# A grouped convolution computed with its taps stationary in four array tiles, then turned

**Profiler page.** One profiled execution on the slowest core, in us unless ns is written; L12 is line 12 of the kernel. 1 busy time (PEld: TensorE's weight loads), 2 busy tenths in 40 slices (PEclk: granted clock), 3 DMA queues, 4 the chain that ended last, 5 costly groups with the idle time before them and its releaser, 6 DMA issues.

```text
span 292.9 us, 5293 instructions
## 1 busy us (share of the span) xinstructions
PE 263.4 (90%) x1989; PEld 212.4 (73%) x1989; DVE 94.5 (32%) x179; ACT 105.0 (36%) x187; POOL 87.2 (30%) x78
## 2 busy tenths in 40 slices
PE   2919999999999999999999999999999999897540
PEld 1408888988887888887898789779977897684110
DVE  1435348326322532243233522252216221010010
ACT  5511212311552176117611662157314741232330
POOL 4000000032015600670057004720463035404782
PEclk9995899999999999999999999999999999999875
DMA  6539541543147614741564345444364325535363
GB/s 212 208 124 225 151 195 36 131 141 92 34 112 161 117 30 125 154 100 35 142 116 111 61 107 106 145 72 107 87 156 79 78 47 140 97 82 114 90 72 38
DMA packets 39070, 32.43 MB, mean 111 GB/s; under 512 B 5514, under 2 KB 35082, under 8 KB 38546
## 3 DMA queue, kind: packets, MB, share of 16 engines
q1 hardware_dynamic: 32914, 23.88, 29.3%
q0 software_dynamic: 6144, 8.39, 17.7%
HBM read 15.20 MB, written 12.86 MB: 96 GB/s over the span
## 4 chain that ended last, share of the span: by engine, by line
PE 85%; DMA 6%; issue 2%; POOL 1%; DVE 1%; ACT 1%; POOLq 1%; SPq 0%; ACTq 0%; DVEq 0%
PE ps_a L694 15%; PE ps_b L707 11%; PE ps_b L709 10%; PE ps_b L708 10%; PE ps_up L729 6%; PE ps_a L707 6%; PE ps_a L662 6%; PE ps_a L708 5%; PE ps_a L709 5%; PE ps_dn L744 4%; DMA kern_tab<-kern 3%; PE ps_b L702 2%; POOL out_t L310 1%; DMA gat<-ztab,index 1%; DMA ztab<-z 1%
## 5 line engine op out<-in xcount | busy, mean ns | idle before, releaser
L310 POOL DMA_INDIRECT out_t<-oT,isc x28 | 44.5, 1589 | 101.3 <-ACT oT L413 94.9
L301 POOL DMA_INDIRECT gat<-ztab,index x32 | 31.4, 981 | 79.0 <-issue 77.8
L694 PEld LDWEIGHTS ps_a<-pb,x1p 128*128 128x128 f32 x384 | 44.6, 192 | 3.4 <-issue 2.8
L694 PE MATMUL ps_a<-pb,x1p 128*128 128x128 f32 x384 | 46.3, 277 | 0.0
L707 PE MATMUL ps_a<-y_h,dw_h 128*128 128x256 f32 x128 | 37.4, 292 | 0.0
L709 PE MATMUL ps_a<-y_h,dw_l 128*128 128x256 f32 x128 | 35.9, 280 | 0.0
L708 PE MATMUL ps_a<-y_l,dw_h 128*128 128x256 f32 x128 | 35.9, 280 | 0.0
L407 ACT ACTIVATE act<-ps_up 128x512 f32<-128x512 f32 x56 | 28.9, 604 | 13.4 <-PE ps_up L729 13.4
L384 ACT CAST y_h<-yf 128x512 fp32r<-128x512 f32 x16 | 9.9, 620 | 61.1 <-DVE yf L500 47.2
L707 PE MATMUL ps_b<-Wt_h,y_h 128*128 128x512 f32 x60 | 25.7, 429 | 1.2 <-DVE x L562 0.8
L562 DVE TENSOR_TENSOR x<-ps_b,xr 128x512 f32<-128x512 f32 x15 | 10.4, 692 | 47.9 <-PE ps_b L709 47.9
(11 more groups left out here) (112 smaller groups left out, 351.7 us busy)
## 6 DMA issues: line engine op xcount, KB each, us to landing
xs<-in_x SPq DMA_DIRECT2D x16, 256.0 KB, 3.7
x1p<-x SPq DMA_DIRECT2D x64, 64.0 KB, 2.2
ztab<-z SPq DMA_DIRECT2D x16, 256.0 KB, 2.6
out_t<-x1T SPq DMA_DIRECT2D x16, 256.0 KB, 3.1
stage_w<-in_down SPq DMA_DIRECT2D x1, 1024.0 KB, 7.0
stage_w<-in_Wt SPq DMA_DIRECT2D x1, 1024.0 KB, 8.9
stage_w<-in_up SPq DMA_DIRECT2D x1, 1024.0 KB, 7.9
conv_bias<-ctx_b_tab SPq DMA_DIRECT2D x1, 1024.0 KB, 4.8
```

The source lines that it names most:

```text
L301: pool.indirect_dma_start(out=gat[:, t, :], out_offset=None, in_=ztab[odd], in_offset=bass.IndirectOffsetOnAxis(ap=ig[:, t:t + 1], axis=0) ...
L310: pool.indirect_dma_start(out=out.rearrange("l (c t) -> (l c) t", t=TN), out_offset=bass.IndirectOffsetOnAxis(ap=index[:, t:t + 1], axis=0 ...
L694: last = mm(bank[:, P * b:P * b + P], x1p[:, BG * g + b, k:k + M], Bp("W3")[:, P * k:P * k + P], start=k == 0, stop=k == TAPB - 1)
```

**Old kernel.**

| What | Before |
|---|---|
| Median of 3 runs | 294.65 us |
| Profiled execution, own time | 294.79 us |
| Its span | 292.9 us |
| TensorE (PE) busy | 263.4 us, 90% |
| DVE, ACT, POOL busy | 94.5, 105.0, 87.2 us |
| PE on the chain that ended last | 85% |
| Granted TensorE clock, mean | 0.961 |
| Convolution, L694 | 384 records, 46.3 us |
| Turns of x1, L702, one stretch of four | 0.60 us |
| x1p copy, 64 KB, issue to landing | 2.2 us |
| ztab store, 256 KB, issue to landing | 2.6 us |

**Reference program.**

```python
# layer 0: per-sample channel mixing, then a linear layer with routed low-rank terms
h = gelu(gelu(cond @ W0 + b0) @ W1 + b1); att = softmax(h @ W2 + b2)
y = einsum('boi,bih->boh', einsum('bk,koi->boi', att, weight), x) + (att @ bias_k)[:, :, None]
coeffs = softmax(mean over channels of y @ Wq.T @ keys.T / sqrt(128))
x1 = x + y @ W_org.T + einsum('be,bser,ero->bso', coeffs, einsum('bsi,eir->bser', y, lora_down), lora_up)
# layer 1: convolution with 9 taps, 4 groups of 8 channels, and a bias per sample and channel
z = conv1d(x1, w, pad=4, groups=4) + (cond @ c_weight.T)[:, :, None] + side[None, :, None]
# then 16 heads over 32 permuted positions each
t = z[..., perm].reshape(-1, 16, 32)
out = x1 + (gelu(t @ up) @ down).reshape(..., 512)[..., inverse of perm]
```

**Patch.** The stationary operand is now a 64x64 block of taps (16 output channels by 4 phases, from 16 input channels by 4 phases), and x1p streams with 512 columns, four samples at once. The two halves of the channels (i) take the row halves of the array, the two halves of the samples (h) its column halves, so that a chunk has 12 products in four tiles instead of 24 of 128x128 with 128 columns. They are issued in one place. z now comes out with channels on the partitions: its bias is one number per partition and sample, added by DVE into a new buffer zc; eight TensorE transposes turn zc, ACT copies it into z, and one DMA stores both groups. The bias table comes from small products in the setup and not from a broadcast load. The banks used are ps_up0 to 3, and the place of the work in the order of TensorE and ACT changes.

```diff
@@ -39,7 +39,8 @@
 SCORE_SCALE = 1.0 / (C * float(KD) ** 0.5)
 assert NCH % 2 == 0 and NG == 2 and NL == 2
 TAPB = 3
-
+CP = C // 2
+NB = CB // 2
...
-        conv_bias = sb("conv_bias", [P, B * C])
+        conv_bias = sb("conv_bias", [P, 2, NCH * NB])
+        cw_rep, side_rep = sb("cw_rep", [P, 2, PH, CP]), sb("side_rep", [1, 2, PH, CP])
+        taps = sb("taps", [P, TAPB, PH, CP])
...
+        zc = sb("zc", [P, 2, NB, M])
...
-            def store_z(j, g, odd):
-
-                if g == 0:
-                    for t in range(HT):
-                        before(sp, s_g[t], 16 * (j - 1))
-                cols = slice(P * g, P * g + P)
-                sp.wait_ge(s_zf, NG * j + g + 1)
-                sp.dma_start(ztab[odd][:, cols].rearrange("(m r) t -> m r t", r=PH),
-                             z[:, :, cols]).then_inc(s_zt[g], 16)
-                sp.wait_ge(s_xe, NG * j + g + 1)
-                sp.dma_start(out[:, bass.ds(j * TN + P * g, P)].rearrange("(m r) t -> m r t", r=PH),
-                             x1T[:, :, cols]).then_inc(s_xo[g], 16)
+            def store_z(j, odd):
+
+                for t in range(HT):
+                    before(sp, s_g[t], 16 * (j - 1))
+                sp.wait_ge(s_zf, 2 * (j + 1))
+                sp.dma_start(ztab[odd].rearrange("(m r) t -> m r t", r=PH), z[:, :, :]).then_inc(s_zt, 16)
+
+            def store_x1(j):
+
+                for g in range(NG):
+                    cols = slice(P * g, P * g + P)
+                    sp.wait_ge(s_xe, NG * j + g + 1)
+                    sp.dma_start(out[:, bass.ds(j * TN + P * g, P)].rearrange("(m r) t -> m r t", r=PH),
+                                 x1T[:, :, cols]).then_inc(s_xo[g], 16)
 
             def chunk(i, odd, more=True):
-                for g in range(NG):
-                    if there(i - 1):
-                        store_z(i - 1, g, 1 - odd)
-                    if more:
+                if more:
+                    for g in range(NG):
                         load_x(i + 1, g)
+                if there(i - 1):
+                    store_z(i - 1, 1 - odd)
+                    store_x1(i - 1)
...
-            sp.wait_ge(s_cc_b, 1)
-            sp.dma_start(ctx_b_tab.rearrange("a (b o) -> (a b) o", b=B), ctx_b[:, :]).then_inc(s_ct_b, 16)
-            sp.wait_ge(s_ct_b, 16)
-            sp.dma_start(conv_bias[:, :], ctx_b_tab.broadcast_to([P, B * C])).then_inc(s_cb, 16)
...
@@ -390,10 +392,18 @@
                               scale=SCORE_SCALE, accum_out=sc_st[:, 2:3]).then_inc(s_se, 1)
 
             def x1_out(j, g):
+
                 before(sc, s_xo[g], 16 * j)
                 sc.wait_ge(s_xt, NG * j + g + 1)
                 sc.copy(x1T[:, :, P * g:P * g + P].rearrange("p r (b o) -> p r b o", b=BG),
-                        ps_b[:, :].rearrange("p (b o r) -> p r b o", b=BG, r=PH)).then_inc(s_xe, 1)
+                        ps_up[g][:, :].rearrange("p (b o r) -> p r b o", b=BG, r=PH)).then_inc(s_xe, 1)
+
+            def z_out(j, n):
+
+                before(sc, s_zt, 16 * j)
+                sc.wait_ge(s_zr, 2 * j + n + 1)
+                sc.copy(z[:, :, :].rearrange("p r (h n q o) -> p n h q r o", h=2, n=2, o=CP)[:, n],
+                        ps_up[2 + n][:, :].rearrange("p (q h r o) -> p h q r o", q=4, h=2, r=PH)).then_inc(s_zf, 1)
...
@@ -434,18 +444,19 @@
                 scores_exp(i)
 
             def chunk(i, more=True):
-                x1_out(i - 1, 0)
                 if there(i - 2):
                     gelu(i - 2, 1)
                 for g in range(NG):
                     keep_x(i, g)
                 h_high(i, 0)
                 if there(i - 2):
-                    out_tiles(i - 2, 0)
-                x1_out(i - 1, 1)
+                    for f in range(NF):
+                        out_tiles(i - 2, f)
+                for n in range(2):
+                    z_out(i - 1, n)
                 h_high(i, 1)
-                if there(i - 2):
-                    out_tiles(i - 2, 1)
+                for g in range(NG):
+                    x1_out(i - 1, g)
                 if more:
                     next_y(i + 1)
                 gelu(i - 1, 0)
...
-            def z_full(j, g, bank=ps_a[0]):
-                before(ve, s_zt[g], 16 * j)
-                ve.wait_ge(s_cv, NG * j + g + 1)
-                bias = conv_bias[:, bass.ds(j * TN + P * g, P)].rearrange("p (b o) -> p b o", b=BG)
-                ve.tensor_tensor(z[:, :, P * g:P * g + P].rearrange("p r (b o) -> p b r o", b=BG),
-                                 bank[:, :].rearrange("p (b r o) -> p b r o", b=BG, r=PH),
-                                 bias.unsqueeze(2).broadcast_to([P, BG, PH, C]), ALU.add).then_inc(s_zf, 1)
+            def z_bias(j):
+
+                for i in range(2):
+                    before(ve, s_zr, 2 * j)
+                    ve.wait_ge(s_cv, j + 1)
+                    by = conv_bias[:, i, bass.ds(j * NB, NB)].unsqueeze(2).broadcast_to([P, NB, M])
+                    ve.tensor_tensor(zc[:, i, :, :], ps_up[i][:, :].rearrange("p (b m) -> p b m", b=NB), by,
+                                     ALU.add).then_inc(s_zc, 1)
...
-                z_full(i - 1, 0)
                 coef_turned(i)
                 h_full(i, 0)
                 h_low(i, 0)
-                z_full(i - 1, 1)
+                z_bias(i - 1)
                 h_full(i, 1)
                 h_low(i, 1)
...
+            ve.tensor_copy(cw_rep[:, :, :, :], A("cwT").rearrange("p (i o) -> p i o", i=2).unsqueeze(2).broadcast_to(
+                [P, 2, PH, CP])).then_inc(s_cr, 1)
+            ve.tensor_copy(side_rep[:, :, :, :], A("side")[0:1, :].rearrange("p (i o) -> p i o", i=2).unsqueeze(
+                2).broadcast_to([1, 2, PH, CP])).then_inc(s_cr, 1)
...
+            ve.wait_ge(s_cx, 1)
+            ve.tensor_copy(conv_bias[:, :, :],
+                           ps_up[1][:, 0:2 * NCH * NB].rearrange("p (i n) -> p i n", i=2)).then_inc(s_cb, 1)
+            ve.wait_ge(s_pb, 16)
+            for i in range(2):
+                rows = slice(R * i, R * i + R)
+                ve.tensor_copy(taps[rows, :, :, :],
+                               Bp("W3").rearrange("p (k r o) -> p k r o", k=TAPB, r=PH)[rows, :, :, CP * i:CP * i + CP]
+                               ).then_inc(s_cb, 1)
...
-            def conv(j, g, last_chunk=False):
-
-                bank = ps_a[g if last_chunk else 0]
-                if g == 0 and not last_chunk:
-                    pe.wait_ge(s_yf, NG * (j + 1) + 1)
-                elif bank is ps_a[0]:
-                    before(pe, s_zf, NG * j + g)
-                else:
-                    pe.wait_ge(s_hf, NL * (j + 1))
-                for b in range(BG):
-                    pe.wait_ge(s_xp[BG * g + b], 16 * (j + 1))
-                    for k in range(TAPB):
-                        last = mm(bank[:, P * b:P * b + P], x1p[:, BG * g + b, k:k + M],
-                                  Bp("W3")[:, P * k:P * k + P], start=k == 0, stop=k == TAPB - 1)
+            def conv(j):
+
+                activated, landed = value(HPT * NF * j, taken), value(16 * (j + 1), filled)
+                pe.wait_ge(s_cb, 3)
+                before(pe, s_ga, activated)
+                for b in range(CB):
+                    pe.wait_ge(s_xp[b], landed)
+                for k in range(TAPB):
+                    for h in range(2):
+                        for i in range(2):
+                            rows = slice(R * i, R * i + R)
+                            last = mm(ps_up[i][R * h:R * h + R, :], taps[rows, k, :, :].rearrange("p r o -> p (r o)"),
+                                      x1p[rows, NB * h:NB * h + NB, k:k + M], start=k == 0, stop=k == TAPB - 1)
                 last.then_inc(s_cv, 1)
-                if g == 0:
-                    pe.wait_ge(s_x1, NG * j + NG)
-                else:
-                    pe.wait_ge(s_xe, NG * j + g)
-                for b in range(BG):
-                    last = pe.transpose(ps_b[:, P * b:P * b + P], x1p[:, BG * g + b, 1:1 + M], A("ident"))
-                last.then_inc(s_xt, 1)
+
+            def turn_z(j):
+
+                pe.wait_ge(s_zc, 2 * (j + 1))
+                for n in range(2):
+                    for q in range(4):
+                        last = pe.transpose(ps_up[2 + n][:, P * q:P * q + P], zc[:, q % 2, 2 * n + q // 2, :], A("ident"))
+                    last.then_inc(s_zr, 1)
+
+            def turn_x1(j):
+
+                pe.wait_ge(s_zc, 2 * (j + 1))
+                for g in range(NG):
+                    for b in range(BG):
+                        last = pe.transpose(ps_up[g][:, P * b:P * b + P], x1p[:, BG * g + b, 1:1 + M], A("ident"))
+                    last.then_inc(s_xt, 1)
...
+                if f == 0:
+                    pe.wait_ge(s_zf, 2 * (j + 1))
+                    pe.wait_ge(s_xe, NG * (j + 1))
...
-                        pe.wait_ge(s_xe, NG * i)
+                        pe.wait_ge(s_x1, NG * i)
...
-                conv(i - 1, 0)
```

(116 more changed lines are left out.)

**Effect.** Slower: a run takes 2.6% more time than it did.

The changed kernel takes 301.82 us (median of 4 runs, 300.04 to 304.32), against 294.06 us for the kernel before (one run more than in the table): 1.026 times as long (95% interval 1.021 to 1.031). It is slower, where 286.5 us had been forecast.

A forecast was written before the change was run, and what follows sets the result against it. TensorE was taken to bound the loop, so its savings come off the end unless a wait replaces them. 294.65 - 10.5 (loop) + 2 (waits) + 2 (tail) - 0.5 (setup) = 287.6, stated as 286.5 us, range 281.5 to 292.5.

The forecast's parts named there:

- the term for new waits: In the loop, waits for x1p and the longer z chain: 0.3 us a chunk allowed for both, 2 us in all.
- x1p and the z chain: In the loop, x1p copies in about 5 us into the chunk, convolution at 5.4; z chain 4.8 us, before 3.6.
- The price of the convolution: Per chunk, twelve 64x64 products with 512 columns through four tiles take 3.0 us, in place of about 5.4.
- The case named for a slower kernel: Tiles sharing rows or columns run two at a time, convolution keeps 5.3 us, kernel near 302; slower by over 1%: 0.08.
- The eight turns of z: Per chunk, the eight added turns cost about 0.9 us, from four in 0.60 us busy with some overlap.
- The sum: A chunk loses about 1.5 us, seven chunks 10.5; with waits, tail and setup the total is 287.6, said as 286.5.
- The tail: After the loop, no other work hides the x1p wait and longer z chain: an estimated 2 us added.
- The setup: Before the chunks, losing a broadcast load that few things waited for gains 0.5 us at best.

**Why the prediction was wrong.**

**The main cause.** The change took the first half of the convolution away from the head of each chunk, and with it the work that had covered a wait. There up_fill, the first product of the heads, writes four PSUM banks that ACT must first have emptied with four gelus. Before, TensorE spent 3.4 us on that half, its turns and the coefficients, and the gelus were done 1.4 us before up_fill asked. In the changed kernel up_fill comes 0.3 us after the products, and TensorE waits 1.74 us in each of the six chunks, 10.3 us in all. A period of the loop was 30.43 us before and 30.36 us after, in four periods of five (the fifth, with a fall of the clock, took 31.94): what the cheaper convolution gave, the wait took back. Two runs show it from both sides. With only TensorE's order altered in the changed kernel, so that the first half of the low-rank product came ahead of up_fill and the second ahead of the convolution, the wait was gone, the period fell to 29.15 us, and the kernel took 290.84 us against 295.04 for the one before. With only up_fill moved ahead in the kernel before, its convolution untouched, a wait of 2.00 us appeared in each chunk and the kernel took 316.36 us.

**Why it is slower and not just equal.** The spans differ by 6.7 us, and the starts of the chunks in the two traces divide them: 1.1 us before the first chunk; 2.7 us in the first chunk; 1.2 us in the next five, of which one fall of the clock is 1.6; 0.2 us gained in the last; 1.9 us in the tail. In the first chunk the old first half had also covered the coefficients' softmax (1.49 us of wait now) and the x1p copies (1.37 us), and the granted clock was at 0.50 (1.2 GHz) in between. The shares of the setup and of the first chunk hold for these two traces only: in the trace with three unused products in the tail, whose head is that of the changed kernel, the x1p wait was 0.52 us, and the first chunk cost 2.1 us. In the tail TensorE waits 2.86 us for x1p, and the convolution behind it runs at half clock, 4.33 us for 2.74; with three unused products in that wait the convolution took 2.74 us again and the tail was 1.6 us shorter. The same tail came about in the trace without the table switch, where the wait was 2.84 us and the clock didn't fall. So 1.6 us is what the fall costs, and it doesn't follow every such wait. The windows of the changed kernel around the fall in the loop; the third number from the end is the granted clock:

```profile
200.00:203.00 3.00, 1.62 (x10) 0.96 (x9) 1.25 (x5) 2.99 (x5) 0.22 (x1) 1.00 0.12 17
203.00:205.00 2.00, 1.64 (x16) 1.18 (x16) 0.00 (x0) 0.22 (x1) 0.00 (x0) 0.63 0.38 91
205.00:207.00 2.00, 2.00 (x12) 1.71 (x9) 0.00 (x0) 1.50 (x4) 0.00 (x0) 0.52 0.16 40
207.00:209.00 2.00, 2.00 (x18) 1.88 (x17) 0.00 (x0) 1.58 (x4) 0.00 (x0) 1.00 0.00 0
```

What falls first is the busy time (1.62 of 3.00 us), then the clock, and TensorE pays for the same wait twice.

**The step that failed** is the term for new waits, 0.3 us a chunk and 2 us in all. The prediction said that what the change takes from TensorE in the loop comes off the end "unless a wait replaces it", and then listed the new waits without this one, which took 1.74 us a chunk, 10.3 us in all. The list had x1p and the z chain; for the loop both were rightly small: no wait for x1p and none for the gathered rows shows there. It followed the data of the convolution. It didn't ask what the convolution's old place had hidden for others, or what up_fill waits for when it comes 3.4 us sooner. The rows for it were in the trace before: gelus from 167.34 to 169.41, up_fill at 170.81, and the new order put it at about 167.7. That gives 1.7 us, the wait that was measured.

**The price of the convolution was right.** In four 64x64 tiles it takes 2.74 us a chunk against 5.45 in two halves; an estimate of 3.0 had been made from the packed 128x32 products. That four tiles ran at once shows beside the three unused products of the tail, which have the whole array and 512 columns each: one after another they were 2.84 us busy, as long as the twelve in tiles. The case named for a slower kernel, tiles that run only two at a time, with about 302 us, met the time by accident: its mechanism didn't occur. The Trainium skill, "TensorEngine Tiling (Array Packing)", section "Tiling Modes", says that the tiles of 64x64 are four and work independently; the trace agrees with 2.74 us. The eight turns of z cost 0.79 us, for 0.9 estimated. All in all, once ACT's table switch was taken out (the exponential replaced by Gelu), the wait was 0.27 us, a period was 1.54 us shorter than before the change, and the kernel took 286.77 us. The sum had 1.5 us a chunk: it held for a kernel almost without the gelu wait. That the 286.77 us lie beside the 286.5 forecast is luck in part: in that trace the first chunk began 2.5 us earlier than in the changed kernel's, which no run explains. With the wait taken away by TensorE's order alone the kernel took 290.84 us, inside the range and 4.3 us above the forecast.

**The tail** had been given 2 us and cost 1.9. The mechanism named, the x1p wait and the longer z chain, explains little of it: with the clock kept up in that wait 0.3 us was left. The fall of the clock, 1.6 us, hadn't been counted.

**The setup** had been credited 0.5 us, and up to the first chunk the changed kernel's trace is 1.1 us longer. No run shows that the change did either. The broadcast load that went had nobody waiting for it. The first addition of mix_bias, which waits for another load, began at 26.48 us for 25.54, but in the three other traces with the changed setup it began at 25.54 to 25.73. And one and the same setup isn't equally long in two traces: the kernel before with up_fill moved began its first chunk 1.1 us earlier than the kernel before.

**What the wait consists of.** After the scores ACT has the exponential, a table load of 1.28 us, and the gelus, 2.06 us. The Trainium skill, "ScalarE: Activation LUTs", section "What ACT_TABLE_LOAD costs", gives about 1283 ns for the load and says that a switch costs more than that, about 2.66 us with the drain. The trace agrees on the load, 1.28 us; but the load starts 0.01 us after ACT's instruction before it ends, the gelus start 0.02 us after the load ends, and without the switch the wait was 1.47 us shorter. So the page's larger figure doesn't show here.

**What to carry to other kernels.**

Before work is moved or shortened on the engine that sets the time, look at what runs beside it in its old place: list the next instructions of that engine, when they will now come, and when the other engines will have freed their buffers. A product that comes 3.4 us sooner meets every wait that those 3.4 us had hidden. Where a wait appears, fill it with work that depends on neither side, as the low-rank product did here; and count a wait of 2 us on TensorE at up to 3.6 us, since the clock may fall behind it.

**What the runs showed of the hardware.**

- Four 64x64 tiles that each stream 512 columns of plain f32 ran side by side, also where two of them share rows and stream different data: 12 products in 2.74 us, 0.23 us each. Three products of the whole array with 512 columns were 2.84 us busy, one after another. One product of the whole array with 128 columns, the same work, took 0.22 us.
- Short waits bring TensorE's clock down, but not every time, and their length alone doesn't decide. After waits of 1.92 to 2.00 us at the head of a chunk the granted clock fell to 0.50 in five chunks of six. After 1.66 to 1.74 us it fell in two of twelve (the changed kernel and the one with the tail filled). After the 1.49 us in the first chunk it fell in all three traces that have it, after 1.09, 1.41 and 0.59 us in none, and after about 2.85 us in the tail in one of two. A fall in the loop cost about 1.6 us.
